# Moving pair transposes and layer work by a quarter tile in a recommendation kernel

### What is the reference?

```python
e = jnp.stack([tbl_f[ids[:, f]] for f in range(26)], axis=1)
sd = jnp.einsum('bfd,bd->bf', e, dense)
ss = jnp.einsum('bfd,bgd->bfg', e, e)
pairs = ss[:, iu, ju]                      # the upper triangle
z = jnp.concatenate([dense, sd, pairs], axis=1)
h = jnp.concatenate([z, dense], axis=1)    # 607 columns
h = jnp.maximum(h @ W_top1 + b_top1, 0.0)  # 512
h = jnp.maximum(h @ W_top2 + b_top2, 0.0)  # 256
y = h @ W_top3
```

### What does the change do?

The first pair transpose of a group goes from the third quarter to the second, behind the row transposes; the other two go from the fourth to the third. The start of the stretch over which the seven layer pieces are spread goes one quarter earlier, and its end stays. For groups of two tiles followed by one of two, this moves only the first of the seven (quarters 0,0,1,2,3,4,5 become -1,0,1,2,3,4,5). For group 6 the quarters 0,0,0,0,1,1,1 of tile 15 become -1,-1,-1,0,0,1,1. For group 7 all seven pieces were in the list at the end; three pieces of the first layer now stand in the last quarter of tile 15. No instruction is added or taken away.

```diff
         after[e + 1, 0] += rows_of(g)[:2]
-        after[e + 1, 1] += rows_of(g)[2:]
-        after[e + 1, 2] += pairs_of(g)[:1]
-        after[e + 1, 3] += pairs_of(g)[1:]
+        after[e + 1, 1] += rows_of(g)[2:] + pairs_of(g)[:1]
+        after[e + 1, 2] += pairs_of(g)[1:]
 
         layers = layer1_of(g) + layer2_of(g) + layer3_of(g)
-        start, end = BURSTS * (e + 2), BURSTS * (g_last[g + 1] + 1) + 2
+        start, end = BURSTS * (e + 2) - 1, BURSTS * (g_last[g + 1] + 1) + 2
         for n, part in enumerate(layers):
             t, i = divmod(start + (end - start) * n // len(layers), BURSTS)
```

### What does the profiler show before the change?

One profiled execution on the slowest core, in us unless ns is written; L12 is line 12 of the kernel. 1 busy time (PEld: TensorE's weight loads), 2 busy tenths in 40 slices (PEclk: granted clock), 3 DMA queues, 4 the chain that ended last, 5 costly groups with the idle time before them and its releaser, 6 DMA issues.

```text
span 412.9 us, 14002 instructions
## 1 busy us (share of the span) xinstructions
PE 368.3 (89%) x6241; PEld 336.2 (81%) x6241; DVE 228.1 (55%) x311; ACT 178.4 (43%) x512; POOL 271.1 (66%) x288
## 2 busy tenths in 40 slices
PE   0847867886999999999999999999999999988896
PEld 0846766785899989999899989998999989876786
DVE  3856765484736684658556774668466763221220
ACT  2316532344235453546253723454354625653332
POOL 5777777777777777777777777777777777500000
PEclk9995998798999999999999999999999999999669
DMA  7759944332333332432335233333253222100000
GB/s 192 186 138 240 265 106 117 79 85 65 81 89 80 84 80 71 110 86 71 81 90 106 71 81 84 86 82 91 67 104 88 72 53 61 46 3 2 2 2 1
DMA packets 24571, 36.08 MB, mean 87 GB/s; under 512 B 6908, under 2 KB 18300, under 8 KB 24512
## 3 DMA queue, kind: packets, MB, share of 16 engines
q1 hardware_dynamic: 15552, 16.82, 17.7%
q0 software_dynamic: 8960, 18.37, 17.2%
HBM read 35.16 MB, written 0.01 MB: 85 GB/s over the span
## 4 chain that ended last, share of the span: by engine, by line
PE 68%; POOL 19%; issue 6%; ACT 3%; DMA 2%; DVE 1%
POOL rows_in L407 19%; PE pick_ps L446 13%; PE pick_ps L448 12%; PE mlp_ps L511 10%; PE gram_ps L465 8%; PE turn_ps L429 7%; PE mlp_ps L522 7%; PE mlp_ps L507 4%; PE mlp_ps L492 3%; PE mlp_ps L480 3%; ACT pairs_row L565 2%; PE mlp_ps L533 2%; DMA rows_in<-tbl,ids_sb 1%; DMA ids_sb<-ids 1%; ACT vecs L698 1%
## 5 line engine op out<-in xcount | busy, mean ns | idle before, releaser
L407 POOL DMA_INDIRECT rows_in<-tbl,ids_sb x280 | 270.3, 965 | 86.9 <-issue 82.6
L593 DVE TENSOR_TENSOR hots<-id_rows,row_of 125x1024 fp32r<-125x1024 int32 (+1 forms) x149 | 172.6, 1173 | 110.7 <-PE pick_ps L448 106.2
L446 PE MATMUL pick_ps<-hots,tab_hi 125*128 125x256 f32 x570 | 168.6, 325 | 17.8 <-DVE hots L593 17.5
L448 PE MATMUL pick_ps<-hots,tab_lo 125*128 125x256 f32 x570 | 150.3, 292 | 0.0
L446 PEld LDWEIGHTS pick_ps<-hots,tab_hi 125*128 125x128 f32 x570 | 114.3, 201 | 20.8 <-issue 18.7
L448 PEld LDWEIGHTS pick_ps<-hots,tab_lo 125*128 125x128 f32 x570 | 114.7, 201 | 0.9
L698 ACT COPY vecs<-turn_ps 128x128 f32<-128x128 f32 (+3 forms) x154 | 64.3, 510 | 58.6 <-PE turn_ps L429 58.2
L429 PE MATMUL turn_ps<-ident,rows_in 128*128 128x128 f32 x296 | 51.8, 295 | 18.3 <-DMA rows_in<-tbl,ids_sb 13.2
L465 PEld LDWEIGHTS gram_ps<-vecs 128*26 128x26 f32 x4096 | 44.1, 104 | 12.0 <-issue 2.6
L465 PE MATMUL gram_ps<-vecs 128*26 128x26 f32 x4096 | 52.6, 192 | 1.4 <-ACT vecs L711 1.1
L429 PEld LDWEIGHTS turn_ps<-ident,rows_in 128*128 128x128 f32 x296 | 33.4, 146 | 22.1 <-DMA rows_in<-tbl,ids_sb 14.7
(11 more groups left out here) (34 smaller groups left out, 155.2 us busy)
## 6 DMA issues: line engine op xcount, KB each, us to landing
id_rows<-id_columns SPq DMA_DIRECT2D x31, 256.0 KB
rows_in<-tbl,ids_sb POOLq DMA_INDIRECT x280
vecs<-tbl SPq DMA_DIRECT2D x3, 448.0 KB
rows_in<-dense SPq DMA_DIRECT2D x16, 64.0 KB
id_rows<-id_columns SPq DMA_DIRECT2D x6, 128.0 KB
w_pairs<-W_top SPq DMA_DIRECT2D x3, 234.0 KB
w_pairs<-tbl SPq DMA_DIRECT2D x1, 560.0 KB
hidden<-tbl SPq DMA_DIRECT2D x1, 560.0 KB
```

Of the source, the lines that this page charges most:

```text
L407: nc.gpsimd.indirect_dma_start(rows_in[:, k % E_RING, i, :], None, tables[f], bass.IndirectOffsetOnAxis(ap=ids_sb[:, t * F + f:t * F + f + ...
L446: nc.tensor.matmul(out, tab_hi[0:KR, chunk_at[i] + c, :], hots[0:KR, a % HOT_RING, k, :], start=(c == 0), stop=False)
L448: mm = nc.tensor.matmul(out, tab_lo[0:KR, chunk_at[i] + c, :], hots[0:KR, a % HOT_RING, k, :], start=False, stop=(c == chunks[i] - 1))
L593: nc.vector.tensor_tensor(hots[0:KR, a % HOT_RING, 0:w, :], id_rows[0:KR, u % ID_RING, at:at + WIDE].unsqueeze(1).to_broadcast([KR, w, WIDE]),
```

### How long did it take before?

| | |
|---|---|
| median of three runs | 412.88 us |
| profiled execution | 414.79 us, span 412.9 us |
| TensorE matmul busy | 368.3 us (89%) |
| VectorE busy | 228.1 us (55%) |
| ScalarE busy | 178.4 us (43%) |
| GpSimd busy | 271.1 us (66%) |
| mean granted clock of TensorE | 0.954 |

### What was expected?

The prediction took TensorE as the bound in the middle, with the end deciding. Its terms, 1 + 1.5 - 0.9 + 2.5 - 0.6 - 2 = +1.5 us, gave 414.4 us, range 410.0 to 418.0 us.

### Faster or slower?

Run time went up by 2.0%.

The changed kernel takes 422.32 us (median of 4 runs, 419.07 to 423.08) against 413.87 us for the kernel before in the same comparison: a ratio of 1.0204, 95% interval 1.0154 to 1.0253. It is slower by about 2%, and the time lies above the predicted range. In a second comparison it took 421.34 us against 415.21 us, a ratio of 1.0195 (1.0087 to 1.0302). The profiled execution took 423.08 us, its span is 421.3 us. The new code has one line less, so L491 is the line that was L492, and so on.

The account below looks back on a forecast made before the run.

Parts of the forecast that it names:

- The pair transposes wait in the middle: Middle of the kernel: the first pair transpose waits for row copies, about 0.2 us in six groups, +1 us.
- Tile 15: the pair transpose's wait grows from 0.73 us: Tile 15: group 7's first pair transpose waits about 1.48 us; with group 6's exposed activation, together +1.5 us.
- Three first-layer pieces cover the wait of 0.88 us for the Gram copy: Ahead of the last row transposes: group 7's moved pieces cover the Gram copy wait, -0.9 us.
- Without these pieces the row takes are exposed: Between the last row transposes: takes of 1.5 to 1.9 us are no longer hidden, about +2.5 us.
- Better overlap in tile 14: Tile 14: its layers start earlier and overlap better, giving back 0.6 us.
- The low clock ends no later than before: Near the end: the low clock ends no later, so one moved piece at the fast level gives about 2 us back.
- a clock that stays low to the end: Kernel's end: new waits make TensorE less busy, giving 418 us; slower by over 1% had chance 0.20.

### Why was the prediction wrong?

The main cause of the measured outcome is TensorE's clock in the list at the end. The change took three of the four first-layer pieces out from between the last group's row transposes. TensorE then stands idle there for 0.63, 1.49 and 0.42 us, and behind these gaps, at 402 us, its granted clock falls from 1.00 to 0.50 and stays there until 415 us. From the last group's first pair transpose to the end the changed kernel needs 19.60 us for the work that took 13.74 us before: +5.86 us of the +8.4 us between the two profiled executions. In a second profile of the changed kernel it is +5.71 us of +5.4 us. With the same order and 11 unused matmuls in the gaps, this stretch took 13.75 us and the kernel 416.95 us instead of 422.32 us. With only those three pieces moved, the kernel before became 4.0 us slower (1.0097), and the stretch took 19.6 us. In the five profiles without these gaps it took 13.7 to 13.8 us.

Point by point:

- *The pair transposes wait in the middle, about 0.2 us in six groups, +1 us.* Right in mechanism, too small in size: the waits last up to 0.4 us, five of them 1.8 us in total between 125 and 352 us. With the wait in tile 15 and a clock that falls in tile 14 in some executions, moving the pair transposes alone costs 3.3 us (1.0079).
- *Tile 15: the pair transpose's wait grows from 0.73 us, and a second-layer piece right behind the fourth first-layer piece exposes the activation, +1.5 us.* The wait grew to 1.39 us, +0.66 us. The second half did not happen: no idle stands ahead of that second-layer piece, which by its code begins with the three inputs made earlier.
- *Three first-layer pieces cover the wait of 0.88 us for the Gram copy, -0.9 us.* Right: the last group's first row transpose at 396.25 us waits for nothing.
- *Without these pieces the row takes are exposed, +2.5 us.* Right as far as the idle time goes: the waits there are 0.24 + 0.63 + 1.49 + 0.42 = 2.78 us instead of 0.29 + 0.21 = 0.50 us, +2.3 us. What these waits did to the clock behind them is missing from the term.
- *Better overlap in tile 14, -0.6 us.* From tile 14's first Gram burst to the list at the end, the stretch is 0.4 us shorter. As the Gram copy takes off 0.88 us and the longer wait adds 0.66 us, some 0.2 us is left for the overlap, with the clock in it.
- *The low clock ends no later than before, so that one moved piece at the upper level gives 2 us back.* This is the step that failed. The dense pieces did bring the clock up, at 395 us instead of 398.6 us. This paid for the 2.3 us of new waits: up to the first pair transpose the list took 9.73 us in both kernels, the three pieces included. (The size was not well founded, as six matmuls at 0.83 us instead of 1.49 us save 0.66 us, and one piece has only two more.) But the gaps that the same move opened brought the clock down a second time, at 402 us, and it came back only after 415 us. The sum put this second fall at nothing, and it cost +5.86 us. The prediction did name a clock that stays low to the end, with 418 us, but gave all outcomes over 1% slower a chance of 0.20; it priced the gaps as idle time and not as the cause of a second fall.

The rest of the loss is less well placed. The kernel with its gaps filled is still some 3.5 us slower than the one before (1.0084). In its profile the list up to the first pair transpose, the extra matmuls included, is 2.4 us longer than before (12.14 us instead of 9.73 us). How the remainder divides between the waits of the pair transposes and the clock in tile 14 stays open: the costs of the parts do not add up to that of the whole, and the time at which tile 14 begins varies by itself by 2.5 us.

### What carries over to other kernels?

Independent matmuls between pieces that wait for each other can be worth more than the idle time they cover: here 2.5 us of gaps were followed by a low clock that cost 5.9 us. Before such filler is moved to an earlier place, look at what is left in the place it leaves, above all near the end: here the work behind the gaps kept TensorE busy for 12.57 of 13 us and still ran at the lower clock until it was nearly done. In a forecast, each cluster of new gaps wants its own question: what does TensorE run afterwards, and what does it cost at half the clock?

### What did the runs show of the hardware?

In the changed kernel the clock fell although no single gap was longer than 1.49 us. In the 5 us ahead of the fall, from 397 to 402 us, TensorE was busy for 2.46 us at a granted clock of 1.00. It then stayed at 0.50 although TensorE was busy for 12.57 of the next 13 us. The two other profiles with the same gaps agree: TensorE was busy for 2.47 and 2.78 of 5 us ahead of the fall, and in all three the low stretch lasted 13.6 to 13.7 us (here from 402.0 to 415.6 us). Shorter waits with dense work behind each did not bring the clock down: with the four first-layer pieces back in place the row transposes waited 0.52, 0.77 and 0.68 us, TensorE was busy for 3.09 of 5 us, and the clock stayed at 1.00.

Where the gaps were filled TensorE was busy for 3.76 of 4 us and the clock stayed at 1.00 through the next 10 us. So adding work made the program faster: 11 matmuls, busy for 5.25 us, took some 5 us off the time.

The first 14 tiles of one and the same code took 354.12 us in one profile and 356.60 us in another, and 31 runs of the kernel before reached from 410.22 to 422.41 us. One profile of each kernel is not enough to place a difference of 2 us there.
